# One program block for graph layer and attention, with each core's queries in two phases

### What is the reference?

```python
x = x + _L0_gnn_ref(_layernorm(x, axis=-1), adj, adj, gnn_weight, gnn_bias)
x = x + _L0_ffn_ref(_layernorm(x, axis=-1)[None], ...)[0]

def _L0_gnn_ref(node_features, edge_features, adj, weight, bias):   # x 2048x128, adj 2048x2048
    neighbor_node_features = adj @ node_features
    neighbor_edge_features = jnp.einsum('ij,ji->i', adj, edge_features)[:, None]
    support = jnp.concatenate((node_features, neighbor_node_features, neighbor_edge_features), axis=1)
    return support @ weight + bias

def _L0_ffn_ref(...):                       # nh = 4 heads, ne = 4 query sets, d = 32
    sx = jnp.einsum('bsh,ndh->bnsd', x, hl_w) + hl_b[None, :, None, :]
    pad = sx == 0
    q = jnp.einsum('bnsd,neod->bneso', sx, wq)
    k = jnp.einsum('bnsd,nod->bnso', sx, wk)
    v = jnp.einsum('bnsd,nod->bnso', sx, wv)
    scores = jnp.einsum('bnesd,bntd->bnest', q, k) * d ** 0.5 + causal
    qkv = jnp.einsum('bnest,bntd->bnesd', jax.nn.softmax(scores, axis=-1), v)
    out = transposed(jnp.where(pad[:, :, None], 0.0, qkv)).reshape(b, nh, s, ne * d)
    gs = jax.nn.softmax(jnp.einsum('bnsf,nef->bnse', out, gate_w) + gate_b, axis=-1)
    mixed = jnp.einsum('bnsed,bnse->bnsd', out.reshape(b, nh, s, ne, d), gs)
    hn = layernorm(mixed + sx, ln_g, ln_b)
    fx = hn, heads side by side
    pm = fx == 0
    hx = jax.nn.relu(jnp.where(pm, 0.0, fx @ fc1_w.T + fc1_b))
    hx = jnp.where(pm, 0.0, hx @ fc2_w.T + fc2_b)
    fout = layernorm(hx + fx, fnorm_g, fnorm_b).reshape(b, s, h)
    fg = jax.nn.softmax(fout @ fgate_w.T, axis=-1)
    return (fout.reshape(b, s, nh, d) * fg[..., None]).reshape(b, s, h)
```

### What was edited?

The three blocks become one. Each core's 256 queries are attended in two phases, the first 192 (token groups 0 to 2) for all four heads and then the last 64 (group 3); each phase has its own gating, normalising and feed-forward (two tiles of 96 rows, then one of 64), and its own store. Score products take two key tiles at a time and query blocks of 32 tokens by 4 query sets. Keys and queries leave for device memory in high and low parts and come back stacked, where before the keys were placed from SBUF and the queries came stacked from TensorE. One bank of PSUM holds both the sum of values and the sum of probabilities of a head. The division by the sum of probabilities moves behind the turn to rows, the reciprocal square roots of the end go from ScalarE and VectorE to a power on GpSimd, and the second feed-forward product comes out with tokens on the rows, so that the turn back falls away. The order of each engine's work comes from a list scheduler (`plan`) that the program runs on durations written in it.

```diff
-BATCHES = [(1, 0, 2 * OG), (2, 2 * OG, OG), (3, 3 * OG, OG)]
 ...
-TAIL = ["norm", "chunk 13", "features", "chunk 14", "chunk 15", 0, "chunk 16", "first keys", "chunk 17", "chunk 18", "keys",
-        "chunk 19", "chunk 20", 1, "chunk 21", 2, "chunk 22", 3, "chunk 23", "values", "chunk 24", "chunk 25", "turn"]
 ...
-STRIP_SLOTS = [9, 10, 12, 13] + list(range(17, 53))
 ...
-COLS_AT, TURN_AT, PROJECT_AT = (31, 46, 55), (33, 48, 57), (37, 52, 61)
 ...
-        graph(nc, a, t)
 ...
-        attend(nc, t)
-        finish(nc, t, out)
 ...
+PHASES = (0, 1)
+FIRST_BLOCK, LAST_BLOCK = (0, NQ - 2), (NQ - 2, NQ)
+Q0, NOWN = (0, OWN - OG), (OWN - OG, OG)
+ROWS, TILES = (96, 64), (2, 1)
+LAST_GROUP = (NG - 2, NG - 1)
 ...
+CHAIN = ("turn", "norm", "features", "keys", "queries", "values")
+CLOSE = ("fx", "fc1", "fc2", "fout", "olog")
+MISC = [("y", g) for g in range(NG)] + [(what, g) for g in range(NG) for what in CHAIN]
+for _ph in PHASES:
+    MISC += [("own", _ph)] + [("rows", _ph, h) for h in range(NH)] + [(what, _ph) for what in CLOSE]
 ...
+TOPS = []
+for _g in range(NG):
+    _ends = [ph for ph in PHASES if LAST_GROUP[ph] == _g]
+    for _h in range(NH):
+        _mine = [("chunk", _h, b, c) for b in (2 * _g, 2 * _g + 1) for c in range(_g + 1)]
+        if _ends and _h:
+            _mine.insert(2, ("maxturn", _ends[0], _h - 1))
+        TOPS += _mine
+    if _ends:
+        TOPS.append(("maxturn", _ends[0], NH - 1))
+CHUNKS = [use for use in TOPS if use[0] == "chunk"]
+TURNS = [(ph, h) for ph in PHASES for h in range(NH)]
+UNITS = []
+for _ph in PHASES:
+    for _h in range(NH):
+        for _m in range(LAST_BLOCK[_ph]):
+            _b, _end = max(FIRST_BLOCK[_ph], _m), LAST_BLOCK[_ph]
+            _cuts = [_b, _b + 3, _end] if _end - _b > 4 else [_b, _end]
+            UNITS += [(_ph, _h, _m, b0, b1) for b0, b1 in zip(_cuts, _cuts[1:])]
 ...
+STEPS = []
+for _u in range(len(UNITS)):
+    STEPS += [(_u, (0, 1))] if 2 * unit_cols(_u) <= GW else [(_u, (0,)), (_u, (1,))]
+LAST_STEP = [max(i for i, (u, _) in enumerate(STEPS) if u == v) for v in range(len(UNITS))]
+LAST_UNIT = [max(u for u, unit in enumerate(UNITS) if unit[:2] == turn) for turn in TURNS]
 ...
+SETS = ((0, 0, NH), (1, 0, NH - 1), (1, NH - 1, NH))
+MIX = ["inv", "lw", "logit", "bias", "max", "shift", "gsum", "ginv", "share", "weight", "shared", "mixed", "resid",
+       "sum", "centred", "var", "vare", "normed"]
+FIN = ["gx", "fxr", "nonzero", "base", "nzr", "hidden", "hidden_m", "rows2", "fcout", "sum2", "centred2", "var2", "vare2", "normed2", "scaled2", "fout",
+       "omax", "oshift", "osum", "oinv", "oshare", "gated", "result"]
+def plan():
+    lines, work = {}, {}
+    def add(engine, rank, key, cost, *deps):
+        lines.setdefault((engine, rank), []).append(key)
+        work[key] = (cost, deps)
 ...
+        add("PE", 2, ("keys", g), 0.9, ("sx", g), ("xncopy", NG + g))
+        add("PE", 2, ("queries", g), 0.6, ("sx", g))
+        add("ACT", 2, ("hik", g), 0.7, ("keys", g), *([("keysout", g - 1)] if g else []))
+        add("DVE", 2, ("lok", g), 0.8, ("hik", g))
+        add("ACT", 2, ("hiq", g), 0.4, ("queries", g), *([("queriesout", g - 1)] if g else []))
+        add("DVE", 2, ("loq", g), 0.5, ("hiq", g))
+        add("PE", 2, ("values", g), 0.8, ("lok", g))
+        add("ACT", 2, ("vcopy", g), 0.7, ("values", g))
+        add("SP", 3, ("keysout", g), 0, ("lok", g))
+        add("SP", 3.1, ("keysin", g), 0, ("keysout", g), ("cols", 0), ("product", EDGE_END[0] - 1))
+        add("SP", 3.2, ("queriesout", g), 0, ("loq", g))
+        add("SP", 3.3, ("queriesin", g), 0, ("queriesout", g), ("cols", 1), ("product", EDGE_END[1] - 1))
+    add("SP", 1, ("fillk",), 0.7, ("cols", 0), ("product", EDGE_END[0] - 1))
+    add("SP", 2, ("fillq",), 0.7, ("cols", 1), ("product", EDGE_END[1] - 1))
 ...
+    for i, (u, halves) in enumerate(STEPS):
+        ph, h, m, b0, b1 = UNITS[u]
+        n = unit_cols(u) * len(halves)
+        deps = [("exp", i - SCORE_BANKS)] if i >= SCORE_BANKS else [("product", len(ALL_EDGES) - 1), ("acccopy", NG - 2)]
+        add("PE", 3, ("scores", i), 0.06 + 0.00045 * n + (0.08 * len(halves) if b0 == m else 0),
+            ("maxrow", TURNS.index((ph, h))), *deps)
+        add("ACT", 3, ("exp", i), 0.15 + 0.00085 * n, ("scores", i), ("std", 2 * NG - 1),
+            *([("pv", u - PROB_RING), ("pair", u - PROB_RING)] if u >= PROB_RING else []))
+    for u, (ph, h, m, b0, b1) in enumerate(UNITS):
+        n, turn = unit_cols(u), TURNS.index((ph, h))
+        deps = [("exp", LAST_STEP[u])]
+        if u == FIRST_UNIT[turn]:
+            deps += [("mask", turn - 1)] if turn else [("acccopy", NG - 1)]
+            deps.append(("vcopy", LAST_GROUP[ph]))
+        add("PE", 4.5, ("pv", u), 0.12 + 2 * max(0.15, n / 2350.0), *deps)
+        add("POOL", 3, ("pair", u), 0.22 + 0.0022 * n, ("exp", LAST_STEP[u]),
+            *([("sums", u - PAIR_RING)] if u >= PAIR_RING else []))
+        add("PE", 4.5, ("sums", u), 0.05 + max(0.15, n / 2350.0), ("pair", u))
+        if u == LAST_UNIT[turn]:
+            add("DVE", 2.5, ("mask", turn), 0.5, ("pv", u), ("sums", u), ("ownf_in", ph))
 ...
+        best = None
+        for engine, some in ready.items():
+            first = min(some)[0]
+            start, rank, key = min((item for item in some if item[0] <= first + PATIENCE), key=lambda item: item[1])
+            if best is None or start < best[0]:
+                best = (start, engine, rank, key)
+        if best is None:
+            stuck = [keys[at[line]] for line, keys in lines.items() if at[line] < len(keys)]
+            raise ValueError(f"no order: {[(k, [d for d in work[k][1] if d not in done]) for k in stuck]}")
+        start, engine, rank, key = best
+        at[engine, rank] += 1
+        left -= 1
+        ran[key] = engine
+        free[engine] = done[key] = start + work[key][0]
+        if engine == "SP":
+            free[engine] = start + 0.6 * {"keysin": 3, "queriesin": 3, "ownf_in": 4}.get(key[0], 1)
+            done[key] = free[engine] + 2.2
+        order.setdefault(engine, []).append(key)
+    return order, done
+ORDER, PLANNED = plan()
 ...
+        banks = [ctx.enter_context(nc.psum_tensor(f"bank{i}", [P, GW], F32)) for i in range(8)]
+        strips, acc, misc, tops = banks[0:2], banks[2:4], banks[4:6], banks[6:8]
+        score_banks, out_bank = banks[0:3], banks[3]
+        key_store = nc.dram_tensor("key_store", (NG, 2, P, GW), F32, kind="Internal").ap()
+        query_store = nc.dram_tensor("query_store", (NG, 2, P, 2 * BW), F32, kind="Internal").ap()
 ...
+            def store_keys(g):
+                sp.wait_ge(lok_ready, g + 1)
+                sp.dma_start(key_store[g].rearrange("r p s -> p r s"), key_parts[:].bitcast(F32)).then_inc(keys_out, 16)
+            def place_keys(g):
+                sp.wait_ge(keys_out, 16 * (g + 1))
+                sp.wait_ge(acc_full, 1)
+                sp.wait_ge(product_done, EDGE_END[0])
+                for r, part in enumerate((0, 1, 0)):
+                    sp.dma_start(keys[D * r:D * r + D, :, group_cols(g)].bitcast(F32),
+                                 key_store[g, part].rearrange("(n d) s -> d n s", d=D)).then_inc(keys_in[g], 16)
+            def store_queries(g):
+                sp.wait_ge(loq_ready, g + 1)
+                sp.dma_start(query_store[g].rearrange("r p s -> p r s"), query_parts[:].bitcast(F32)).then_inc(queries_out, 16)
+            def place_queries(g):
+                sp.wait_ge(queries_out, 16 * (g + 1))
+                sp.wait_ge(acc_full, 2)
+                sp.wait_ge(product_done, EDGE_END[1])
+                for r, part in enumerate((0, 0, 1)):
+                    sp.dma_start(queries[D * r:D * r + D, :, 2 * g:2 * g + 2, :].rearrange("r n b q -> r n (b q)").bitcast(F32),
+                                 query_store[g, part].rearrange("(n d) s -> d n s", d=D)).then_inc(queries_in[g], 16)
+            def place_max_row(turn):
+                ph, h = TURNS[turn]
+                sp.wait_ge(neg_ready, turn + 1)
+                b0, b1 = FIRST_BLOCK[ph], LAST_BLOCK[ph]
+                sp.dma_start(queries[KR:KR + 1, h, b0:b1, :].bitcast(F32),
+                             neg_max[0:b1 - b0, turn % 2, :].bitcast(F32)).then_inc(max_row_in[turn], 16)
 ...
+            def add_pair(u):
+                n = unit_cols(u)
+                pool.wait_ge(exp_done, LAST_STEP[u] + 1)
+                if u >= PAIR_RING:
+                    pool.wait_ge(sums_done, u - PAIR_RING + 1)
+                slot = probs[:, u % PROB_RING]
+                pool.tensor_tensor(pair[:, u % PAIR_RING, 0:n], slot[:, 0:n], slot[:, n:2 * n], ALU.add).then_inc(pair_ready, 1)
 ...
+                elif what == "rstd":
+                    s = n[0]
+                    ph, h0, h1 = SETS[s]
+                    pool.wait_ge(mix_done[s], MIX.index("vare") + 1)
+                    pool.tensor_tensor(mix_part(s, "rstd"), mix_part(s, "var"),
```

(203 more changed lines are left out.)

1735 lines of the change are left out of this document (780 added, 955 removed), and 3 rows, old and new, of the table names.

### What did one profiled run look like?

The page is one execution under the profiler, slowest core; times in us unless marked ns, Lnnn a source line. Parts: engine busy times, 40 slices in busy tenths (PEclk is TensorE's granted clock), DMA queues, the critical chain, the costliest instruction groups (busy, mean ns, idle before and its releaser), DMA issues. The chain is left out here.

```text
span 278.3 us, 4288 instructions; the slowest of 8 cores (272.0 to 278.3 us)
## 1 busy us (share of the span) xinstructions
PE 219.4 (79%) x1597; PEld 126.9 (46%) x1597; DVE 147.2 (53%) x389; ACT 75.9 (27%) x146; POOL 89.2 (32%) x82
## 2 busy tenths in 40 slices
PE   0288999979798958977957986999999998993222
PEld 0145545545464523632634565546546556652111
DVE  2731024584656761360487762576776761475543
ACT  2103200000120003522432325434433635451322
POOL 5000035874575530000000002643644555860000
PEclk9999999999999968978897975999999999996555
DMA  5999999965303710300230002500000000000000
GB/s 91 339 338 321 338 353 343 339 244 99 56 19 95 128 23 2 92 22 0 59 77 1 19 0 54 128 3 3 0 2 0 2 2 3 0 4 2 1 0 19
DMA packets 9317, 25.19 MB, mean 91 GB/s; under 512 B 1456, under 2 KB 5168, under 8 KB 7248
## 3 DMA queue, kind: packets, MB, share of 16 engines
q1 hardware_dynamic: 9296, 24.91, 31.0%
HBM read 19.45 MB, written 0.39 MB: 71 GB/s over the span
## 5 line engine op out<-in xcount | busy, mean ns | idle before, releaser
L640 PE MATMUL acc<-adj,y 128*128 128x512 f32 x128 | 68.0, 630 | 0.0
L376 POOL TENSOR_TENSOR col_sums<-col_sums,edge_prod 128x512 f32<-128x512 f32 (+3 forms) x36 | 39.3, 1092 | 58.7 <-DVE edge_parts L434 55.3
L1235 POOL TENSOR_TENSOR pair_probs<-probs 128x1024 f32<-128x1024 f32 (+7 forms) x32 | 45.4, 1418 | 37.7 <-PE sums L1113 25.0
L1164 ACT ACTIVATE probs<-scores 128x1024 f32<-128x1024 f32 (+7 forms) x64 | 36.7, 622 | 44.1 <-PE scores L1091 44.1
L434 DVE CUSTOM_DVE_ANT_0 edge_prod<-strip,adj 128x512 f32<-128x512 f32 (+3 forms) x40 | 24.1, 609 | 38.3 <-PE strip L653 19.5
L1180 DVE TENSOR_REDUCE chunk_max<-chunk 128x1 f32<-128x512 f32 (+1 forms) x54 | 33.9, 640 | 19.7 <-PE chunk L194 19.5
L653 PEld LDWEIGHTS strip<-ident,adj 128*128 128x128 f32 x136 | 17.0, 142 | 27.2 <-issue 27.2
L640 PEld LDWEIGHTS acc<-adj,y 128*128 128x128 f32 x128 | 22.7, 204 | 12.4 <-issue 12.1
L653 PE MATMUL strip<-ident,adj 128*128 128x128 f32 x136 | 21.9, 277 | 7.0 <-DVE edge_parts L434 7.0
L1091 PE MATMUL scores<-queries,keys 128*128 128x512 f32 (+9 forms) x96 | 27.1, 377 | 0.0
L1103 PE MATMUL outT<-probs,v_all 128*32 128x256 f32 (+15 forms) x512 | 24.0, 288 | 1.6 <-ACT probs L1164 1.6
(11 more groups left out here) (162 smaller groups left out, 261.1 us busy)
## 6 DMA issues: line engine op xcount, KB each, us to landing
adj<-adj_blocks SPq DMA_DIRECT2D x16, 1024.0 KB, 29.4
keys<-hi_k SPq DMA_DIRECT2D x30, 64.0 KB, 2.0
x<-x_tokens SPq DMA_DIRECT2D x4, 256.0 KB, 7.2
keys<-fills SPq DMA_DIRECT2D x1, 1024.0 KB, 9.1
keys<-lo_k SPq DMA_DIRECT2D x15, 64.0 KB, 2.0
pack<-weights SPq DMA_DIRECT2D x1, 622.0 KB, 18.8
queries<-fills SPq DMA_DIRECT2D x1, 512.0 KB, 5.4
blocks<-fills SPq DMA_DIRECT2D x1, 512.0 KB, 8.3
```

The lines of the kernel that those rows point to most:

```text
L376: pool.tensor_tensor(col_sums[:, own], col_sums[:, own], edge_prod[:, u % PROD_RING, skip:n], ALU.add).then_inc(cols_added, 1)
L640: pe.matmul(acc[g][:], y[:, c, :], adj[:, g, c, :], start=False, stop=False)
L1164: act.activation(dst, src, ACT.Exp, scale=SCALE).then_inc(probs_ready, 1)
L1235: pool.tensor_tensor(pair_probs[:, pair % 2, :, 0:n], probs[:, u % PROB_RING, :, 0:n], probs[:, (u + 1) % PROB_RING, :, 0:n], ALU.add).the ...
```

### How long did it take before?

| what | value |
|---|---|
| measured time, median of 3 runs | 280.66 us (278.37 to 281.34) |
| the profiled execution's own time | 280.13 us |
| its span on the slowest core (core 6) | 278.3 us |
| spans of the 8 cores | 272.0 to 278.3 us |
| TensorE matmul busy | 219.4 us (79%) |
| VectorE busy | 147.2 us (53%) |
| GpSimd busy | 89.2 us (32%) |
| ScalarE busy | 75.9 us (27%) |

### Faster or slower?

Faster: a run takes 5.1% less time than it did.

The changed kernel takes 265.9 us (middle of its runs) against 280.5 us for the kernel before, run beside it: 0.949 of the time, 95% interval 0.940 to 0.958. That is 14.6 us less, where 17.7 were forecast. The profiled execution took 266.1 us, with a span of 264.3 us on its slowest core (core 1) and 256.1 us on its fastest. Of the changed kernel's four executions three took 265.6 to 266.1 us, and one, with a die at a lower clock, took 282.6 us and is left out of comparisons. Windows are read on the slowest core, which is another one in each profile.

The account below looks back on a forecast made before the run. The prediction took TensorE to bound the kernel (matmuls 219.4 of 278.3 us). Gaps 9, cheaper work 4 and tail 5 sum to 18 us off 280.7, giving 263 us, range 252 to 276.

Parts of the forecast that it names:

- The first two stretches stay as they are: TensorE's idle 15.1 us before 56 us and 6.4 us from 56 to 100 us: left unchanged, no gain counted.
- The first phase fills the gaps from 100 to 170 us, 9 us won: First phase's scores and values fill TensorE's 14.0 us of gaps there; 5 us stay, 9 are won.
- Cheaper queries against more, smaller matmuls: net 3 to 4 us: Queries' small products (6.7 us) become wider; scores take 6% more columns, values and sums twice the matmuls: net 3 to 4 won.
- The tail gives about 5 us: At the kernel's end: border wait (2.6 us), one turn and a table load go, closing work shrinks: about 5 us won.
- the prediction's list of idle places: TensorE idle: 15.1 us before 56, 6.4 to 100, 5.4, 4.3 and 4.3 to 170, 12.8 in the last 18.3.
- The way to the other side: Eight head turns each wait about 3 us for row maximum or output bank: costs 24, ends at 287 us; slower: 0.09.

### Why was the prediction right, and where it was not?

**The main cause.** The change is faster because the graph layer's stage ends earlier and, besides, takes in work that came after it. The last product into the adjacency's banks starts at 122.6 us instead of 137.1 (middle of the cores), and from there to the last sum of probabilities nothing more is gained. Up to that product TensorE sat idle for 16.5 us instead of 26.8. The chunks of the row maximum now run between the adjacency's products: 24 of 80 are done by 124 us, where the hand-written slots had 1 done by 126 us. With the chunks held back to the place that they had, and nothing else changed, the kernel took 273.1 us against 265.9: 7.2 of the 14.6 us. They pay although they fill no waits: held back, the adjacency was done 9.4 us earlier, at 113.2 us, but the first scores came 7.8 us later. The second part is cheaper work in that stage: with the queries' products made three times over, 12 us of them as before the change (11.6) and not 4, it took 270.4 us, 4.5 us more. The two phases gave the third part, up to 6.1 us: with one phase the kernel took 272.0 us.

With all three undone it took 281.2 us, the time of the kernel before. The single sizes add up to 17.8 us, more than the 15.3 that the three lose together: they overlap. That this is just the time of the kernel before is in part chance. Its adjacency was still done 18.4 us ahead of the kernel before, and it lost this again behind it and in a tail that was 4.3 us longer. So the earlier end of the graph layer, with its 10 us less idle time, is seen in the traces, but no run took back the scheduler's order that it came with. Nor did one take back the shared bank of values and sums, the division behind the turn, the power on GpSimd or the second feed-forward product. What each of these is worth stays open.

**Time and direction.** 263 us was forecast, in a range of 252 to 276, and 265.9 was measured. The 14.6 us gained are 82% of the forecast 17.7. That the number came so near is in part luck: half of the forecast sum, 9 us, stood on a mechanism that did not hold, and the largest single part of the gain was not in the sum.

**"The first two stretches stay as they are."** This step failed. TensorE's idle time before 100 us fell from 21.4 to 16.5 us. Chunks did not fill it, as with chunks held back it was 15.5 us; the waits for VectorE's edge strips (3.8 to 2.0 us) and for copies by ScalarE (2.7 to 0.7 us) shrank. The stage also took in new work. The prediction looked for early work only behind 100 us, because the first scores can't start sooner; but chunks need only the keys and queries of the groups that are through, and they start at 80 us.

**"The first phase fills the gaps from 100 to 170 us, 9 us won."** The gap did shrink, by 6.7 us (14.0 to 7.3), but the mechanism failed. The first scores start only when the last group's products are nearly through (139.2 us on core 1, its values at 139.5), so what runs beside its chain are chunks. And with a single phase the last sums come at 237.7 us instead of 237.4, although scores start 27 us later. Two phases shrink the idle time from 140 to 170 us from 8.3 to 2.9 us, and pay this back later. From the first scores to the last sums they have 9 us more of idle time and 9 us more of matmuls for values and sums, which are more and smaller. The step counted filled idle time as gain, without what comes back behind it.

**"Cheaper queries against more, smaller matmuls: net 3 to 4 us."** TensorE's busy time fell by 4.4 us, which looks like a hit, but the unchanged product with the adjacency took 3.8 us less (68.0 to 64.2 us), at a higher granted clock. The queries' products fell by 7.6 us, and those of values and sums grew by 13.4. In work, as far as these groups show it, nothing is won. The place still mattered: 5.4 us of added queries' products ahead of the adjacency's end made it 5.6 us later, and the kernel 4.5 us slower.

**"The tail gives about 5 us."** This was sized too high. It gave 3.2 (26.1 to 22.9 us from the last sums to the end). The missing part was found: the second phase's rows stand in a ring of two banks behind the whole close of the first phase, whose last logits came at 238.1 us on core 1, so all four heads' turns and the mixing of three fall into the tail. With banks of their own for them, the tail took 20.9 us, 5.2 less than before, and the time was 261.7 us. That is 4.2 us which the change left lying. Some 1.6 of them come ahead of the last sums; what gave those was not tried. The reasons that the prediction gave for the 5 us were no wait at a block's border, no table load, one turn less and a smaller close. They were not separated. Closed in one phase, with the first three in place, the tail took 30.3 us, but part of that is this run's order, which ran the mixing of three heads in the tail though its inputs had been ready some 6 us ahead of it. Also, the prediction's list of idle places left out 7.8 us from 245 to 260 us, most of which are part of the tail; none of its terms rests on them.

**The way to the other side,** eight turns that each wait 3 us, did not come: TensorE's only wait for a row maximum's transfer was 2.5 us. It was near, however. With keys laid out by 12 transfers of each group and not 4, the first row maximum left SyncE's queue 9.5 us later and the kernel took 270.4 us. So laying keys out through memory, which the prediction gave no value, is worth 4.5 us, together with the order planned for it. The cause is not how fast a transfer lands, as one from SBUF to SBUF took 2.0 us and one from memory 4.6: the 12 issues of a group hold the queue for 7.3 us.

### What carries over to other kernels?

Before splitting work into phases to fill a gap, ask what else is ready: here, work without a dependency on the late group (the row maxima of finished groups) moved into an earlier stage gave more than the phases did (7.2 us against up to 6.1), and cost no finer matmuls. It paid although it made that stage longer. Compare milestones (stage ends on all cores) and not only idle sums, as idle time that is filled in one stage can come back in the next. Look at each ring of buffers for a user that has long been ready but stands behind a long chain, and count the issues in a transfer queue that also carries something small and urgent.

### What did the runs show of the hardware that was not expected?

- An issue on SyncE's queue takes about 0.6 us for keys from SBUF (12 in 7.32 us, in another group in 8.56), and 0.44 us for those from memory (3 in 1.31 us). An urgent transfer of 3 KB waited about 4 us behind twelve of them.
- A power on GpSimd for a handful of values took 1.64 us for 128x8 (one phase) and 1.01 us for 64x4, where ScalarE's square root took 0.21 us on the chain before, with a table load of 1.28 us behind it.
- The same 128 products of the adjacency took 68.0 us before the change and 64.2 after it. With the chunks held back they took 61.2 us, at a granted clock of 1.00 throughout. Before the change 7 of them took 5.21 us at a clock of 0.68, after it 15 took 6.86 us at 1.00 (100 to 110 us).
- All 8 cores at once ran matmuls without a gap from 80 to 112 us at a granted clock of 1.00, with the chunks held back.
- The granted clock was 0.50 from 230 to 235 us on core 0 of the changed kernel, where small matmuls kept TensorE busy for 4.42 of 5 us.
